# Four turning PSUM banks instead of three, with the keys' transposes among their uses

## The diff under test

The keys' transposes become a use like the others, ("k", n, c), placed ahead of whatever follows the scores of chunk c in the order, and all uses take turns over four banks, `bank[0]` to `bank[3]`. A claim now waits for the use four places earlier. The semaphores `k_tok_done` and `k_tok_ready` give way to the banks' filled and emptied semaphores. No arithmetic, no instruction of the engines' work and no order within an engine changes.

```diff
         def bank_order(n):
             old, new, far = n - 1 >= 0, n + 1 < BLOCKS, n + 2 < BLOCKS
-            here = lambda spot: spots.get((n, spot), [])
+            def here(spot):
+                chunk = [("k", n, int(spot[-1]))] if n < BLOCKS and spot[:-1] == "scores" else []
+                return chunk + spots.get((n, spot), [])
+
             order = here("scores0")
...
         def bank_of(*use):
-            return bank[turning[use] % 3]
+            return bank[turning[use] % 4]
 
         def filled(*use):
-            return sem(f"bank{turning[use] % 3}_filled"), turning[use] // 3 + 1
+            return sem(f"bank{turning[use] % 4}_filled"), turning[use] // 4 + 1
 
         def emptied(*use):
-            return sem(f"bank{turning[use] % 3}_emptied"), turning[use] // 3 + 1
+            return sem(f"bank{turning[use] % 4}_emptied"), turning[use] // 4 + 1
...
                 def claim(*use):
 
                     i = turning[use]
-                    if i >= 3:
-                        pe.wait_ge(sem(f"bank{i % 3}_emptied"), i // 3)
-                    return bank[i % 3]
+                    if i >= 4:
+                        pe.wait_ge(sem(f"bank{i % 4}_emptied"), i // 4)
+                    return bank[i % 4]
...
                     if n or c:
-                        pe.wait_ge(sem("k_tok_ready"), 4 * n + c)
                         pe.wait_ge(sem("attn_ready"), 4 * n + c)
                         pe.wait_ge(sem("o_ready"), 4 * n + c)
                         pe.wait_ge(sem("state_ready"), 17 * b + 4 * e + c + (1 if e or c else 0))
                     cols = slice(c * P, c * P + P)
+                    out = claim("k", n, c)
                     for i in range(4):
-                        mm = pe.transpose(bank[3][:, i * P:i * P + P], feat_k[par][:, i, cols], ident[:, :])
-                    mm.then_inc(sem("k_tok_done"), 1)
+                        mm = pe.transpose(out[:, i * P:i * P + P], feat_k[par][:, i, cols], ident[:, :])
+                    fill(mm, "k", n, c)
...
-                    pe.wait_ge(sem("k_tok_ready"), 4 * n + c + 1)
+                    pe.wait_ge(*emptied("k", n, c))
...
                 def keys(n, c):
-                    act.wait_ge(sem("k_tok_done"), 4 * n + c + 1)
-                    act.copy(k_tok[:, c % 2, :], bank[3][:, :]).then_inc(sem("k_tok_ready"), 1)
+                    act.wait_ge(*filled("k", n, c))
+                    act.copy(k_tok[:, c % 2, :], bank_of("k", n, c)[:, :]).then_inc(emptied("k", n, c)[0], 1)
```

## The program it belongs to

```python
def hedgehog(x, w, b):
    y = einsum('bhnd,ed->bhne', x, w) + b
    return concatenate([exp(y), exp(-y)], axis=-1)

q = hedgehog(split(layernorm(h) @ Wq.T), fmq_w, fmq_b) * scale
k = hedgehog(split(layernorm(h) @ Wk.T), fmk_w, fmk_b)
v = split(layernorm(h) @ Wv.T)
for each chunk of tokens:
    attn = where(mask, q_i @ k_i.T, 0)
    o_i = attn @ v_i + q_i @ S
    S = S + k_i.T @ v_i
h = h + (rms_normed(o) * rms_w) @ Wo.T
# then: h = h + ffn(layernorm(h)), the softmax attention, whose q, k, v are also made in the token stage
```

## Baseline

| what | value |
|---|---|
| median of three runs | 1641.97 us |
| the profiled execution's own time | 1640.1 us |
| its span in the profile | 1638.3 us |
| mean granted TensorE clock | 0.964 of full speed |
| TensorE matmuls busy | 1538.0 us (94%) |
| VectorE busy | 1194.9 us (73%) |
| ScalarE busy | 903.1 us (55%) |
| GpSimd busy | 810.8 us (49%) |

### Its profile

How to read it: one execution, slowest core, us unless ns; L and a number is a source line. 1 busy time by engine, 2 the same in 40 slices (tenths; PEclk the granted TensorE clock), 3 DMA queues, 4 the chain that set the end, 5 groups by cost and what they waited for, 6 DMA issues and landing times.

```text
span 1638.3 us, 33358 instructions
## 1 busy us (share of the span) xinstructions
PE 1538.0 (94%) x13184; PEld 1027.9 (63%) x13184; DVE 1194.9 (73%) x2796; ACT 903.1 (55%) x1778; POOL 810.8 (49%) x368
## 2 busy tenths in 40 slices
PE   4899999999999999987699999999999999999997
PEld 4778888887888877865455555455555555555432
DVE  3567777787787877768588877778887888778820
ACT  3545555555444445532266665666666666656664
POOL 4011111211121100102288797779787987887985
PEclk9999999999999999998599998999999999999999
DMA  6003335322222332235357676485585666866433
GB/s 130 19 19 96 83 83 121 96 81 68 69 64 83 83 85 65 79 93 151 97 126 180 143 156 133 96 200 126 117 185 125 142 154 140 190 131 153 107 82 71
DMA packets 96955, 180.99 MB, mean 110 GB/s; under 512 B 25132, under 2 KB 58976, under 8 KB 85600
## 3 DMA queue, kind: packets, MB, share of 16 engines
q1 hardware_dynamic: 84848, 105.81, 24.0%
q0 software_dynamic: 11568, 73.01, 21.8%
q10 hardware_dynamic: 384, 0.03, 0.0%
HBM read 68.73 MB, written 47.97 MB: 71 GB/s over the span
## 4 chain that ended last, share of the span: by engine, by line
PE 49%; ACT 1%; DVE 0%; issue 0%; POOLq 0%; ACTq 0%; DVEq 0%
PE ab L1595 16%; PE ab L1540 15%; PE ab L1508 13%; PE ab L1568 2%; PE ab L1552 2%; PE ab L1522 1%; ACT probs L1659 1%; PE ab L1515 0%; DVE res L1760 0%; POOLq L1390 0%; DVE wide L1739 0%; DVE inv_rows L1745 0%; ACT wide L1637 0%; ACTq L1658 0%; DVE inv L1741 0%
## 5 line engine op out<-in xcount | busy, mean ns | idle before, releaser
L1659 ACT ACTIVATE probs<-ab 128x512 f32<-128x512 f32 x960 | 498.7, 603 | 292.3 <-PE ab L1595 291.1
L1723 DVE TENSOR_REDUCE part_max<-ab 128x1 f32<-128x512 f32 x888 | 550.5, 680 | 122.4 <-PE ab L1508 121.3
L1702 POOL TENSOR_TENSOR prob_sum<-prob_sum,probs 128x2048 f32<-128x2048 f32 x118 | 549.0, 4652 | 50.6 <-ACT probs L1659 33.4
L1595 PE MATMUL ab<-qs,ks 98*128 98x512 f32 x960 | 406.4, 429 | 9.8 <-ACT probs L1659 4.9
L1508 PE MATMUL ab<-ks,qs 96*128 96x512 f32 x888 | 361.1, 407 | 0.0
L1595 PEld LDWEIGHTS ab<-qs,ks 98*128 98x128 f32 x960 | 182.4, 191 | 231.1 <-ACT probs L1659 119.7
L1540 PE MATMUL ab<-probs,vs 128*32 128x512 f32 x1920 | 257.4, 608 | 0.0
L330 POOL TENSOR_SCALAR resid<-h,res_scale,shift 128x256 f32<-128x256 f32 x64 | 34.8, 556 | 419.5 <-DVE shift L997 395.6
L1508 PEld LDWEIGHTS ab<-ks,qs 96*128 96x128 f32 x888 | 170.7, 192 | 36.8 <-DVE part_max L1723 9.0
L138 POOL DMA_INDIRECT emb<-in_emb,index x64 | 61.7, 964 | 249.8 <-PE tb L499 234.3
L1030 DVE TENSOR_TENSOR attn_t<-four,mask 128x512 f32<-128x512 f32 x128 | 82.2, 684 | 29.1 <-PE four L571 27.7
(11 more groups left out here) (179 smaller groups left out, 2622.7 us busy)
## 6 DMA issues: line engine op xcount, KB each, us to landing
probs<-probs POOLq DMA_DIRECT2D x59, 1024.0 KB, 7.0
ks<-scr_hi SPq DMA_DIRECT2D x76, 256.0 KB, 5.9
scr_hi<-hi SPq DMA_DIRECT2D x52, 256.0 KB, 3.1
scr_lo<-lo SPq DMA_DIRECT2D x52, 256.0 KB, 3.0
ks<-scr_lo SPq DMA_DIRECT2D x38, 256.0 KB, 6.1
vs<-scr_v SPq DMA_DIRECT2D x35, 256.0 KB, 6.9
scr_v<-v SPq DMA_DIRECT2D x16, 512.0 KB, 3.9
qs<-scr_hi SPq DMA_DIRECT2D x120, 64.0 KB, 6.4
```

Source lines behind the costliest of these rows:

```text
L1595: pe.matmul(out[:, :], ks[slot[load_of[g][j]]][0:NEG, kt * P:kt * P + P], qs[g % 3][0:NEG, j * 512:j * 512 + 512], start=True, stop=True)\
L1659: act.activation(probs[:, kt % RING, j * 512:j * 512 + 512], score_bank[i % 3][:, :], ACT.Exp, scale=SCALE).then_inc(sem("unit_emptied"), 1)
L1702: pool.tensor_tensor(acc, other, probs[:, kt % RING, :], ALU.add)\
L1723: dve.tensor_reduce(part_max[:, r % 2, qt, j:j + 1], max_bank[units(g, i) % 3][:, :], AX.X, ALU.max)\
```

## Expected

TensorE, busy over 95% of the token stage, was taken as its bound, with only waits in its own order to win. 1642.0 less 11.4 less about 1, plus about 1 of new waits, gave 1631 us (1626 to 1639).

## Measured

Faster: a run takes 1.6% less time than it did.

| what | before | after |
|---|---|---|
| median | 1641.4 us (4 runs) | 1613.9 us (4 runs: 1611.8 to 1616.1) |
| ratio, 95% interval | | 0.9836, 0.9811 to 0.9861 |
| profiled execution's own time | 1640.1 us | 1615.7 us |
| span in its profile | 1638.3 us | 1614.0 us |
| first matmul of the attention stage | 811.85 us | 787.71 us |

The account below looks back on a forecast made before the run.

Parts of the forecast that it names:

- The first feature's wait: Token stage, next block's first feature: TensorE's bank wait, 11.4 us in 14 turns, goes entirely, with room in what comes next.
- The rest: Bank waits on low parts of q and k, 7.8 us, vanish but gain only 0 to 3 us, about 1 in the sum.
- The exchange of waits: In the same turns, TensorE arrives sooner at the normalised rows of the block two ahead and waits longer than 7.6 us.
- The way to slower: Keys' claim at 64 chunks waits 0.2 us each, 13 us in all; with the 11.4 us unrealised, 1655 us.
- small new waits: Only the keys' bank claims are new waits, their predecessors four places back should be empty; about 1 us given back.

## Review

### Why the prediction was too small

**What the gain is.** TensorE waited in its own order for PSUM banks, and nothing else gave the 27.5 us: with four banks, but every use waiting again for the one that stood three places earlier, the kernel took 1644.1 us, ratio 1.0005 to the kernel before. Put back one at a time, on the changed kernel's 1613.9 us: the first feature's wait 12.2 us, the last key projection's 5.7 us, all the others' 13.1 us, of which an estimated 9 us came with a lower clock. The sum, 31.0 us, is close to the 30.2 us of all together.

**The first feature's wait: right.** The prediction took the 11.4 us of idle time that TensorE spent in 14 turns on the bank of the next block's first feature in full, and saw nothing behind it to take them up. Put back alone it costs 12.2 us. One place shows how such a row understates: 0.64 us idle, but 0.88 us from start to start, as 0.24 us lie under the modelled end of the matmul before.

**The rest: the step that failed.** The prediction counted 0 to 3 us, and about 1 in its sum, for TensorE's waits for banks that come free when VectorE has made the low parts of the second attention's q and k (7.8 us of idle time), since "the last of these is not held by the banks in the short turns". That was read off the order of the early turns. From turn 6 on, the token stage also makes units of the attention stage's first score maxima, in the same banks, and in turns 6 to 14 one such unit stands between the first and the second projection and takes a bank. So in the seven of them whose block has three projections and not four, the use three places before the last key projection is the first query projection, whose bank VectorE frees late. That held TensorE, so ScalarE's last high part, so the normalised rows, for which TensorE waits next. With this wait alone put back the kernel is 5.7 us slower, where the row of idle time shows 2.5 us. The distance from ScalarE's first to its last high part tells it: in these seven turns 2.6 us before and 1.8 to 2.15 us after. It stood in the trace of before: the short turns without such a unit had 1.55 to 1.9 us.

**The exchange of waits: right where it was meant.** The value projections' waits vanish and the wait for the normalised rows grows, from 7.6 to 16.3 us of idle time. With the values' waits put back, a turn without the lower clock is longer by 0.12 us at most, and at equal granted clock the kernel takes the same time (1611.4 us at 0.971, 1611.6 us at 0.969, against 1612 us at 0.970). Its median is still 6.4 us higher, 1620.3 us, as four of its six runs had a clock of 0.961 to 0.964.

**Waits that no row shows: put at nothing.** The prediction counted rows of idle time alone. Behind the units of the maxima the transposes of the attention's outputs started 0.24 to 0.40 us late, waiting for ScalarE to empty a bank, with no idle time in the rows, 2.3 us in eight turns. These and the other uses' waits, without the values', are worth 0.5 to 0.7 us in a turn with maxima at full clock, and 8.1 us of the median, part of which, by the estimate that follows up to 7 us, is clock.

**The granted clock, not considered.** The kernel before ran at 0.965 of the full clock and the changed one at 0.969; taken as time lost at 1.2 GHz this is 57 against 50 us, an estimate of 7 us of the gain at most. The kernels with the small waits of the maxima, the outputs or the values back were at 0.964 to 0.965. Before the falls TensorE's idle stretches were short: between 95 and 690 us no wait of the kernel before is longer than 1.31 us, and the clock fell five times there. It fell five times there in the kernel after as well, for the same 27.3 us at the lower level; what the two traces differ by lies before and behind that stretch. The Trainium skill, "TensorE: Matmul & The Clock Gate", section "A second HAM failure mode: psum-queue depth-cycling", tells of a kernel whose TensorE pauses briefly between groups of matmuls while it cycles through PSUM banks, and whose clock goes back and forth for it. The traces agree in part: in ten microseconds just before turn 12 the clock was 0.81 before and 1.00 after, TensorE 87% busy in both, but just before turn 9 it fell in both kernels. Which of the waits brings the clock down is still open, as the runs with the values' waits had both clocks.

**The way to slower: it did not come.** The fear was that the keys' transposes, which now claim a bank, wait for the use four places back at each of 64 chunks, 13 us in all. TensorE's idle time in front of them rose from 1.8 to 3.6 us between 40 and 700 us, 1.7 us of it in three waits for units of the maxima, not far from the 1 us that the sum gave back for small new waits. The prediction's reason for no other new wait, that no use has a nearer predecessor than before, does not hold for two uses of turn 0 (the second and third feature of block 1, with two keys' uses close before them); no idle row shows them, and that turn took 37.2 us where it had taken 39.7.

### What to carry to other kernels

When banks turn in one order, write down the order of the very turn that is looked at, with every occasional use in it, and count places back: one inserted unit moves every later wait by one bank. Then follow a bank wait through to the engine that is fed from it; a short wait is free only if that engine's last product isn't what TensorE waits for next. Measure waits from start to start, not by the idle time in the rows, and put single waits back, with everything else new, to price them.

### What the runs showed of the hardware

- A wait of TensorE of 0.27 us left no idle time in the rows, and one of 0.88 us was shown as 0.64 us: a 128-column transpose is drawn 0.27 us long and the next one started 0.11 us after it.
- The granted clock fell to 1.2 GHz in a stage in which TensorE was 96% busy (100 to 640 us, before) and waited at most 1.31 us at a time. The runs of one kernel differ with it: 1611.4 us at 0.971 and 1625.2 us at 0.962 for the same program.
